# A pre-LN attention and FFN block: k passes on GpSimd, stores on SyncE's queue, and the W_hidden fold by columns

### What is the reference?

```python
n1   = layernorm(x)                        # applied to the block's input
normed = layernorm(n1) * ln_g + ln_b
h    = silu(normed @ W_hidden + b_hidden); v, gate = split(h)     # 1024 -> 4096
qk   = silu(normed @ W_qk + b_qk)                                 # 1024 -> 2048
q    = qk * os_gamma[0] + os_beta[0]
k    = qk * os_gamma[1] + os_beta[1]
attn = softmax(einsum('bid,biD->bdD', q, k) / 4096)
x1   = x + n1 + (v * attn.sum(-1) * gate) @ W_out + b_out
out  = x1 + gelu(layernorm(x1) @ T(W1).T + b1) @ T(W2).T + b2     # T: ternary weights
```

### What does the change do?

It does three things.

1. In the qk stage, GpSimd instead of VectorE makes k, each of its instructions waiting for the one before; and the transposes and the copy of tile t+1 are issued after the matmuls of tile t and before its silus.
2. The stores of r1, nfm and q go to SyncE's queue, on which the loads of x are.
3. The fold of W_hidden goes column block by column block (0, 4, 1, 5, ...) with two cast buffers, and the matmuls of a group wait for their own column block and not for the whole fold; the load of a group no longer waits for the fold.

```diff
         for fn, waits, inc, amt in self.q[eng_name]:
             if serial and k > 0:
                 eng.wait_ge(self.sem_h[serial], k)
+            if eng_name == "gpsimd" and inc == "pool" and kp > 0:
+                eng.wait_ge(self.sem_h["pool"], kp)
...
-            S.dma("gpsimd", r1_h[t * 128:(t + 1) * 128, :], evacC,
+            S.dma("sync", r1_h[t * 128:(t + 1) * 128, :], evacC,
                   waits=[("dve", r1_t[t])], inc="str1")
...
         for t in range(NT):
-            (wait for core_t[t]; 8 transposes into pT; copy to nfm_wr[t % 2];
-             S.dma("gpsimd", nfm_h3[...], nfm_wr[t % 2], ...))
             if t + 1 < NT:
                 emit_ln1(t + 1)
             for n in range(4):
...
-                t_mmn = S.t("pe")
-                wl = [("pe", t_mmn)]
+                mmn_t[(t, n)] = S.t("pe")
+            if t + 1 < NT:
+                (the same for t2 = t + 1, stored by S.dma("sync", ...))
+            for n in range(4):
+                wl = [("pe", mmn_t[(t, n)])]
...
                 if prev in kaff_t:
-                    wl.append(("dve", kaff_t[prev]))
+                    wl.append(("pool", kaff_t[prev]))
+                    wl.append(("dve", qaff_t[prev]))
                 S.emit("scalar", lambda e, nn=n: e.activation(
                     out=qksilu[nn % 2][:], in_=bank(nn), func=AF.Silu),
                     waits=wl, inc="se")
...
-                S.dma("gpsimd",
+                qaff_t[(t, n)] = S.t("dve")
+                S.dma("sync",
                       q_h[t * 128:(t + 1) * 128, n * 512:(n + 1) * 512],
-                      qch[n % 2], waits=[("dve", S.t("dve"))],
+                      qch[n % 2], waits=[("dve", qaff_t[(t, n)])],
                       inc="stq%d" % (n % 2))
...
-                wl = []
+                wl = [("se", silu_t[(t, n)])]
...
-                S.emit("vector", lambda e, nn=n, tt=t: e.tensor_mul(
+                S.emit("gpsimd", lambda e, nn=n, tt=t: e.tensor_mul(
                     k_tile[tt][:, nn * 512:(nn + 1) * 512], qksilu[nn % 2][:],
                     reps["g1"][:, nn * 512:(nn + 1) * 512]), waits=wl,
-                    inc="dve")
-                S.emit("vector", lambda e, nn=n, tt=t: e.tensor_add(
+                    inc="pool")
+                S.emit("gpsimd", lambda e, nn=n, tt=t: e.tensor_add(
                     k_tile[tt][:, nn * 512:(nn + 1) * 512],
                     k_tile[tt][:, nn * 512:(nn + 1) * 512],
-                    reps["b1"][:, nn * 512:(nn + 1) * 512]), inc="dve")
-                kaff_t[(t, n)] = S.t("dve")
+                    reps["b1"][:, nn * 512:(nn + 1) * 512]), inc="pool")
+                kaff_t[(t, n)] = S.t("pool")
             if t + 2 < NT:
                 sm = "ldx%d" % (t % 2)
                 S.dma("sync", xb[t % 2], x_d[(t + 2) * 128:(t + 3) * 128, :],
                       waits=[("se", sq1_t[t]), ("dve", r1_t[t])], inc=sm)
...
-        for c in range(8):
-            for n in range(8):
+        ubf3a2 = [qsb[:, 0:512], qsb[:, 512:1024]]
+        for n in [0, 4, 1, 5, 2, 6, 3, 7]:
+            for c in range(8):
...
-                wl = [tl, ("pe", t_ubf3a_free), t_invdone]
+                wl = [tl, ("pe", t_ubf3a_free[slot]), t_invdone]
...
+            t_fold_n[n] = S.t("dve")
...
         for g in range(8):
-            wl = [("dve", t_whid_all)]
+            wl = []
...
-                    wl = [ldnfm_t[g]]
+                    wl = [ldnfm_t[g], ("dve", t_fold_n[jh // 4])]
```

More of the change, by code:

```diff
@@ L59, in replay @@
         k = 0
+        kp = 0
         for fn, waits, inc, amt in self.q[eng_name]:
@@ L69, in replay @@
                 k += 1
+            if eng_name == "gpsimd" and inc == "pool":
+                kp += 1
 def build_nc(dbg=False):
@@ L142, in build_nc @@
                   "stn0", "stn1", "str1", "stx1", "stout", "pe", "dve", "se",
-                  "stdbg"]:
+                  "pool", "stdbg"]:
             S.new_sem(stk, s)
@@ L357, in build_nc @@
         kaff_t = {}
+        qaff_t = {}
+        mmn_t = {}
         lnse_t = {}
@@ L421, in build_nc @@
         emit_ln1(0)
-        for t in range(NT):
[L423 to L441, removed]
-                S.dma("gpsimd",
[L443 to L446, removed]
+        for k in range(8):
+            S.emit("tensor", lambda e, kk=k: e.transpose(
+                pT[:, kk * 128:(kk + 1) * 128],
+                normed_bf[:, kk * 128:(kk + 1) * 128], identb[:]),
+                waits=([("dve", core_t[0])] if k == 0 else []), inc="pe")
+        transp_t[0] = S.t("pe")
+        S.emit("vector", lambda e: e.tensor_copy(nfm_wr[0][:], pT),
+               waits=[("pe", transp_t[0])], inc="dve")
+        nfmcopy_t[0] = S.t("dve")
+        S.dma("sync", nfm_h3[:, :, 0:128],
+              nfm_wr[0].rearrange("p (c j) -> p c j", j=128),
+              waits=[("dve", nfmcopy_t[0])], inc="stn0")
+        if dbg:
+            S.dma("gpsimd", nfmf_d.rearrange("(c p) m -> p c m", p=128)[
+                :, :, 0:128],
+                nfm_wr[0].rearrange("p (c j) -> p c j", j=128), inc="stdbg")
+        for t in range(NT):
             if t + 1 < NT:
@@ L461, in build_nc @@
                     start=False, stop=True), inc="pe")
-                t_mmn = S.t("pe")
-                wl = [("pe", t_mmn)]
+                mmn_t[(t, n)] = S.t("pe")
+            if t + 1 < NT:
+                t2 = t + 1
+                wl = [("dve", core_t[t2]), ("dve", nfmcopy_t[t])]
+                for k in range(8):
+                    S.emit("tensor", lambda e, kk=k: e.transpose(
+                        pT[:, kk * 128:(kk + 1) * 128],
+                        normed_bf[:, kk * 128:(kk + 1) * 128], identb[:]),
+                        waits=(wl if k == 0 else []), inc="pe")
+                transp_t[t2] = S.t("pe")
+                wl = [("pe", transp_t[t2])]
+                if t2 >= 2:
+                    wl.append(("stn%d" % (t2 % 2), 16 * ((t2 - 2) // 2 + 1)))
+                S.emit("vector", lambda e, s2=t2 % 2: e.tensor_copy(
+                    nfm_wr[s2][:], pT), waits=wl, inc="dve")
+                nfmcopy_t[t2] = S.t("dve")
+                S.dma("sync", nfm_h3[:, :, t2 * 128:(t2 + 1) * 128],
+                      nfm_wr[t2 % 2].rearrange("p (c j) -> p c j", j=128),
+                      waits=[("dve", nfmcopy_t[t2])], inc="stn%d" % (t2 % 2))
+                if dbg:
+                    S.dma("gpsimd",
+                          nfmf_d.rearrange("(c p) m -> p c m", p=128)[
+                              :, :, t2 * 128:(t2 + 1) * 128],
+                          nfm_wr[t2 % 2].rearrange("p (c j) -> p c j", j=128),
+                          inc="stdbg")
+            for n in range(4):
+                wl = [("pe", mmn_t[(t, n)])]
                 prev = (t, n - 2) if n >= 2 else ((t - 1, n + 2) if t >= 1
@@ L490, in build_nc @@
                           qch[n % 2], inc="stdbg")
-                wl = []
+                wl = [("se", silu_t[(t, n)])]
                 if t in (27, 28, 30, 31) and n == 0:
-                    wl = [("pe", t_setup_pe), ("se", t_setup_se)]
-                S.emit("vector", lambda e, nn=n, tt=t: e.tensor_mul(
+                    wl += [("pe", t_setup_pe), ("se", t_setup_se)]
+                S.emit("gpsimd", lambda e, nn=n, tt=t: e.tensor_mul(
                     k_tile[tt][:, nn * 512:(nn + 1) * 512], qksilu[nn % 2][:],
                     reps["g1"][:, nn * 512:(nn + 1) * 512]), waits=wl,
-                    inc="dve")
-                S.emit("vector", lambda e, nn=n, tt=t: e.tensor_add(
+                    inc="pool")
+                S.emit("gpsimd", lambda e, nn=n, tt=t: e.tensor_add(
                     k_tile[tt][:, nn * 512:(nn + 1) * 512],
                     k_tile[tt][:, nn * 512:(nn + 1) * 512],
-                    reps["b1"][:, nn * 512:(nn + 1) * 512]), inc="dve")
-                kaff_t[(t, n)] = S.t("dve")
+                    reps["b1"][:, nn * 512:(nn + 1) * 512]), inc="pool")
+                kaff_t[(t, n)] = S.t("pool")
             if t + 2 < NT:
@@ L507, in build_nc @@
                 xld_t[t + 2] = (sm, S.t(sm))
-        t_klast = S.t("dve")
+        t_klast = ("pool", S.t("pool"))
         t_qall = [("stq0", S.t("stq0")), ("stq1", S.t("stq1"))]
@@ L572, in build_nc @@
                       q_h3[:, :, 0:128],
-                      waits=t_qall + [("dve", t_klast)], inc="ldq0")
+                      waits=t_qall + [t_klast], inc="ldq0")
                 qld_t = {0: ("ldq0", S.t("ldq0"))}
@@ L584, in build_nc @@
                 qld_t[c + 1] = (sm, S.t(sm))
-            wl = [qld_t[c], ("dve", t_klast)]
+            wl = [qld_t[c], t_klast]
             if c >= 2:
@@ L674, in build_nc @@
                 boutb[0:1, hh * 512:(hh + 1) * 512], stgB[0][0:1, 0:512]),
-                waits=[("ldw0", S.t("ldw0")), ("dve", t_klast)], inc="dve")
+                waits=[("ldw0", S.t("ldw0")), t_klast], inc="dve")
             t_stgB_free[0] = S.t("dve")
@@ L679, in build_nc @@
```

(29 more changed lines are left out.)

### What does the profiler show before the change?

How to read it: one execution, slowest core, us unless ns; L and a number is a source line. 1 busy time by engine, 2 the same in 40 slices (tenths; PEclk the granted TensorE clock), 3 DMA queues, 4 the chain that set the end, 5 groups by cost and what they waited for, 6 DMA issues and landing times.

```text
span 4117.6 us, 39000 instructions; the slowest of 8 cores (4099.2 to 4117.6 us)
## 1 busy us (share of the span) xinstructions
PE 2625.5 (64%) x11767; PEld 1163.0 (28%) x11988; DVE 1251.8 (30%) x2374; ACT 713.7 (17%) x1046; POOL 376.4 (9%) x680
## 2 busy tenths in 40 slices
PE   4245454548999700666687666811489779779778
PEld 3011111113443300332233322301234334334333
DVE  1355555552344423222212222155310110110110
ACT  0033333330000000211122111200212212211211
POOL 0111111111111122000000000011000000000000
PEclk9987777778999955888898888955699889889889
DMA  0322222223544323112211122122110110110110
GB/s 12 82 80 77 84 77 85 77 74 92 134 108 123 98 68 107 43 63 72 72 46 34 65 72 72 42 72 82 57 51 31 41 62 25 38 62 31 31 62 31
DMA packets 147146, 271.16 MB, mean 66 GB/s; under 512 B 79344, under 2 KB 87536, under 8 KB 146944
## 3 DMA queue, kind: packets, MB, share of 16 engines
q0 software_dynamic: 54400, 176.36, 13.3%
q1 hardware_dynamic: 92544, 92.28, 8.6%
HBM read 193.10 MB, written 75.50 MB: 65 GB/s over the span
## 4 chain that ended last, share of the span: by engine, by line
PE 55%; DVE 20%; DMA 10%; issue 8%; ACT 6%; DVEq 1%; POOL 0%; ACTq 0%; POOLq 0%; SPq 0%
PE psum L1029 11%; PE psum L795 11%; PE psum L1064 11%; PE psum L591 10%; PE psum L840 4%; PE psum L454 3%; DMA scrB<-whid 2%; DMA x_h<-scrC 2%; DMA scrB<-w 2%; DMA KT<-wqk 1%; DVE qtm L476 1%; DVE KT L494 1%; DVE qtm L480 1%; DVE KT L498 1%; ACT scrA L973 1%
## 5 line engine op out<-in xcount | busy, mean ns | idle before, releaser
L454 PE MATMUL psum<-wA,nfm 128*128 128x512 bf16 x996 | 299.7, 450 | 320.8 <-DVE nfm L435 318.2
L591 PE MATMUL psum<-KT,scrA 128*128 128x512 bf16 x2007 | 449.4, 384 | 29.9 <-DVE nfm L624 14.6
L1029 PE MATMUL psum<-nfm,KT 128*128 128x512 bf16 x2000 | 454.8, 388 | 14.3 <-DVE nfm L1015 12.2
L795 PE MATMUL psum<-nfm,KT 128*128 128x512 bf16 x2000 | 453.4, 387 | 12.4 <-DMA nfm<-nfm_h 8.7
L1064 PE MATMUL psum<-KT,wA 128*128 128x512 bf16 x2008 | 450.9, 379 | 13.6 <-ACT wA L1040 11.5
L1080 DVE TENSOR_TENSOR scrC<-psum,scrB 128x512 f32<-128x512 f32 x64 | 44.3, 692 | 907.0 <-PE psum L1070 886.4
L591 PEld LDWEIGHTS psum<-KT,scrA 128*128 128x128 bf16 x2048 | 202.0, 99 | 277.1 <-issue 41.8
L1029 PEld LDWEIGHTS psum<-nfm,KT 128*128 128x128 bf16 x2048 | 203.7, 100 | 263.7 <-issue 33.4
L795 PEld LDWEIGHTS psum<-nfm,KT 128*128 128x128 bf16 x2048 | 204.2, 100 | 259.9 <-issue 28.8
L1064 PEld LDWEIGHTS psum<-KT,wA 128*128 128x128 bf16 x2048 | 195.2, 98 | 254.5 <-issue 27.9
L840 PE MATMUL psum<-wA,scrA 128*128 128x512 bf16 x1008 | 237.8, 387 | 32.8 <-DVE scrA L819 23.3
(11 more groups left out here) (130 smaller groups left out, 2050.6 us busy)
## 6 DMA issues: line engine op xcount, KB each, us to landing
scrB<-w POOLq DMA_DIRECT2D x256, 256.0 KB, 3.2
scrB<-x_h SPq DMA_DIRECT2D x64, 512.0 KB, 3.7
scrB<-x SPq DMA_DIRECT2D x32, 512.0 KB, 4.1
r_h<-scrC POOLq DMA_DIRECT2D x32, 512.0 KB, 4.9
q_h<-qtm POOLq DMA_DIRECT2D x128, 128.0 KB, 2.1
scrA<-q_h SPq DMA_DIRECT2D x16, 1024.0 KB, 7.9
scrB<-whid POOLq DMA_DIRECT2D x64, 256.0 KB, 3.1
scrB<-r_h SPq DMA_DIRECT2D x32, 512.0 KB, 4.6
```

What stands on the lines that cost most here:

```text
L454: S.emit("tensor", lambda e, cc=c, nn=n, s2=t % 2: e.matmul(bank(nn), nfm_wr[s2][:, cc * 128:(cc + 1) * 128], wqk_sb[cc][:, nn * 512:(nn + ...
L591: e.matmul(bank(hx * 4 + nn), qslice[sx][:, tx * 128:(tx + 1) * 128], k_tile[tx][:, nn * 512:(nn + 1) * 512], start=(tx == 0), stop=(tx == ...
L795: e.matmul(bank(bkx), whid_ck[cc][:, jhx * 128:(jhx + 1) * 128], nfm_grp[:, cc * 512:(cc + 1) * 512], start=(cc == 0), stop=(cc == 7)),
L1029: S.emit("tensor", lambda e, cc=c, jx=j, bkx=bk: e.matmul(bank(bkx), w1t_ck[cc][:, jx * 128:(jx + 1) * 128], nfm_grp[:, cc * 512:(cc + 1) ...
```

### What were the times without the change?

| What | Value |
|---|---|
| time, median of 2 runs | 4192.28 us (4120.74 to 4263.83) |
| profiled execution, its own time | 4119.13 us |
| span of its slowest core | 4117.6 us |
| TensorE busy over the span | 2625.5 us (64%) |
| VectorE busy | 1251.8 us (30%) |
| ScalarE busy | 713.7 us (17%) |
| GpSimd busy | 376.4 us (9%) |
| stretch 185 to 915 us (qk stage) | VectorE 421.52, TensorE 347.81, ScalarE 245.90 us busy; granted clock 0.74 |
| stretch 1500 to 1680 us (W_hidden fold) | VectorE 60.80, TensorE 18.13 us busy; DMA share 0.32 |

### Faster or slower?

The kernel now needs 4.2% more time.

| What | Before | After |
|---|---|---|
| time, median of all runs | 4120.87 us (10 runs, 4114.94 to 4429.63) | 4364.41 us (12 runs, 4288.57 to 4595.49) |
| ratio | 1 | 1.0421, 95% interval 1.0408 to 1.0435 |
| span of the profiled execution | 4117.6 us | 4294.5 us |
| VectorE busy | 1251.8 us, 2374 instructions | 1308.8 us, 2118 instructions |
| GpSimd busy | 376.4 us | 555.4 us |

The kernel is slower by 4.2%. In more than half of the runs after, and in some of those of other kernels, the cores of one die or both ran at a lower granted clock and took longer; the ratios and the times of the experiments leave these runs out, and the medians in the table do not.

A forecast was written before the change was run, and what follows sets the result against it. The prediction took the qk stage's serial VectorE and ScalarE chain, not TensorE, as the bound where the change acts first. It summed 4119 + 99 + 4 - 8 = 4214 us and predicted 4210 us, 8 times in 10 between 4130 and 4290.

The forecast's parts named there:

- the place: LayerNorm and qk stage: a serial chain of VectorE with ScalarE between, not TensorE, sets the pace; +99 us over 31 tiles.
- a tile of 26.0 us: qk stage: next tile starts at 842.9, so a tile takes 26.0 us, 3.2 more; over 31 tiles +99 us.
- one of its two reasons: qk stage: load of x stands in SyncE's queue behind q's stores and the next reduction needs it, about 5 us.
- 5 us a tile: End of a qk tile: load of x takes 4.1 us to land, about 5 with issue and the store ahead.
- 0.56 us for each of VectorE's two passes on a block: qk column blocks: VectorE's remaining passes keep 0.56 us each; after the last silu they end near 837.9.
- the fourth silu: qk stage: fourth silu waits for GpSimd's four passes over blocks 0 and 1, which end at 836.1; silu takes 0.60.
- the 1.6 us that was estimated: qk stage: one GpSimd pass with handoff, estimated at about three times VectorE's 0.56 us.
- The head of the tile: qk stage: 12.2 us to the transposes stays; transposes (0.61) and copy (0.93 with handoff) precede the blocks, to about 830.8.
- 4 us for k's tail: End of the qk stage: the last tile's k ends some 4 us later, +4 us in the sum.
- The forecast of -8 us: W_hidden fold: the group's load no longer follows the whole fold; most of TensorE's 8.73 us wait goes, -8 us.

### Why was the prediction wrong in its size?

The prediction said slower, 4210 us, and it named the place; the measured ratio of 1.0421 puts the kernel at 4292 us, just above the range of 4130 to 4290 us. It forecast a tile of 26.0 us in the qk stage where 28.4 was measured and 22.8 stood before. Of the 2.4 us that it missed, VectorE's passes are +2.7, the head of the tile +0.4 and the load of x -0.7. So the slowdown was forecast for one of its two reasons, and the other was not seen.

**The main cause.** The qk stage, 698.8 us before, took 873.6 us, and two things did it, of nearly the same weight. The larger is the load of x, which moved behind the stores of q. SyncE issues its DMAs in program order, the last store of q waits for VectorE's last q pass, and the load after it feeds the very next thing that VectorE does: the pass ended at 878.87 us, the load was issued at 879.42, and VectorE went on at 883.19. VectorE waited for it 30 times, 137.8 us in all. With the load alone put at the head of the tile, the stage fell by 131.6 us and the kernel went from a ratio of 1.0421 to 1.0081. The prediction took 5 us a tile for this from the load's time to land; 4.3 us was measured in the tile above and 4.6 on the mean. This step held.

**The step that failed.** The prediction took 0.56 us for each of VectorE's two passes on a block, as before the change, and had GpSimd hold VectorE up in one place only, the fourth silu, which was to wait for four GpSimd passes. So it ended the tile's passes 7.1 us after they began. They took 9.76 us. The wait that it named is not there: no silu waited for GpSimd, and the third and fourth waited for VectorE's own q pass. GpSimd's pass was also cheaper than the 1.6 us that was estimated, 1.15 us and about 0.2 of handoff. What was missing is that VectorE's passes get slower while GpSimd works: 425 ns before, medians of 1053 and 1248 ns after, nearly each of them ending 0.28 us behind a GpSimd pass. So VectorE went at GpSimd's pace through all eight of a tile's GpSimd passes (10.39 us from the first to the last). With GpSimd's passes cut from 512 to 8 columns, all waits left as they were and zeros filled in by VectorE, VectorE's passes went back to 425 ns, the stage fell by 110.1 us and the ratio from 1.0421 to 1.0105. So the whole of what the move of k was to bring to VectorE was lost: eight passes in 9.76 us where sixteen took 9.02. With the load early in both, the stage took 742.0 us with k on GpSimd and 724.1 us with k on VectorE.

The Trainium skill, "SBUF — State Buffer", section "Who interferes with whom", says that VectorE's second read and write port are shared with GpSimd, that the shared pair is an exclusive lock, that an instruction of VectorE with two SBUF inputs contends with a GpSimd instruction that reads SBUF, and that the order of issue decides which of the two is blocked. The traces agree: the q passes, with two inputs in SBUF, end some 0.28 us after the GpSimd pass they ran into, and the copy from PSUM, 0.69 us, is not stretched. GpSimd's passes were seldom stretched (medians 1150 and 1149 ns, longest 1360): 6 of 256 took more than 1.2 us, and all 6 began while a q pass ran. No run separates the lock on the ports from another way in which the two could slow each other; what is shown is that GpSimd's passes stretch VectorE's.

The Trainium skill, "GPSIMD Engine Reference", section "Elementwise — side-by-side cycle accounting", has 4497 ns for an addition of two float32 tensors of 2048 columns. A quarter of that is an estimate of 1.12 us for 512; here, on bfloat16, 1.15 us was measured.

**The head of the tile.** From the first reduction to the first q pass 13.9 us were forecast, and 14.3 measured. The transposes took 1.01 us in place of 0.61: TensorE had been idle for 15.93 us before them, where it had been idle for 1.71 us, and the granted clock around them was 0.50 of full speed (1.2 GHz) in place of 1.00 (2.4 GHz).

**The end of the stage.** The forecast of 4 us for k's tail did not show: the last first reduction came 177.4 us later than before and the first q-k matmul 176.6 us.

**The fold.** The forecast of -8 us was right, 166.3 to 157.9 us. Before, the load of the normalised group was issued behind the whole fold, at 1671.80 us, and TensorE was idle for 8.73 us; now it is issued at 1656.97 us, while the fold goes on to 1851.62, and TensorE is idle for 0.37 us ahead of the first matmul. The order by column blocks and the second cast buffer had no part that can be seen: TensorE still takes all fold products first, and VectorE still waits for each piece to land. No run took this part of the change away alone.

**What the change would have brought.** With the load early, GpSimd's passes at 8 columns and 2.3 us of extra fill a tile on the path, the kernel ran at 0.9978 of before. An estimate for the change without either cost, from the kernel with GpSimd's passes cut and the load late: its stage of 763.5 us, less 77.6 of waits for x and 69 of fill (2.3 us for 30 tiles), plus 7.2 of handoffs, would be 624 us, 75 less than before. That was not run, and it needs k to be made in no time. The next limit is in this sum: 48.7 us in which VectorE waits to write q until the store of two blocks earlier has landed.

### What carries over to other kernels?

A queue is a program: when a store that waits for late work is put ahead of a load on the same queue, the load waits too. Ask of each load on that queue what stands before it and who needs it next, and issue loads whose buffers are free ahead of the stores of the present tile. Before moving elementwise work from VectorE to GpSimd, count it as 1.15 us against 0.43 a pass and expect VectorE's own two-input passes to go at GpSimd's pace (1053 to 1248 ns in place of 425); here sixteen passes on VectorE (9.02 us a tile) beat eight and eight side by side (9.76 us).

### What did the runs show of the hardware that was not expected?

- A two-input bfloat16 pass of VectorE over 128 x 512, 425 ns alone, takes 1053 to 1248 ns (medians) beside GpSimd passes of 1150 ns, and GpSimd's hardly change (6 of 256 took more than 1.2 us).
- GpSimd's two-input pass on bfloat16 takes 1.15 us for 512 columns and 0.20 us for 8.
- The 128 KB stores of q land in 1.8 us from SyncE's queue, 2.1 us from GpSimd's; those of r1, 512 KB, in 2.6 us and 4.9 us (medians). What the other queue is worth in the kernel's time was not measured alone.
